# Weighting and summing the gathered expert rows on POOL instead of DVE

## The chip, the cores and the metric

The kernel runs on one core of a Trainium2 chip. The metric is the device time of one execution in microseconds (us). The kernel before takes 605.56 us, the median of three runs (603.11, 605.56 and 606.71 us).

## The reference, cut to what matters

The input is 8 sequences of 512 tokens with 128 features, 4096 tokens in all. Three blocks are added to it in turn: half of a mixture-of-experts layer, a recurrent layer (a minGRU with a causal convolution), and half of the same mixture-of-experts layer again. Each block works on the layer-normalised input.

```python
x = x + 0.5 * ffn(layernorm(x))      # mixture of experts, first time
x = x + attn(layernorm(x))           # convolution, gates, scan over time, down projection
x = x + 0.5 * ffn(layernorm(x))      # mixture of experts, second time
```

In the mixture of experts each token goes to the two experts with the highest router probability; its result is the sum of the two experts' outputs, each multiplied by the token's normalised score for that expert. A token whose expert is full takes the output of a fallback network instead. This change concerns the step that fetches the two output rows of every token, weights them, and adds them to the residual.

## The kernel before, in words

A token tile is 128 tokens, one on each partition, so there are `NT` = 32 tiles. A batch is one sequence, `TB` = 4 tiles. The residual stays in SBUF as `x_res` [128, 32, 128] in float32.

**First mixture of experts.** DVE and PE route the tokens. POOL scatters the normalised rows to their slots in `slot_rows` in HBM by indirect DMA (L495). PE, ACT and DVE then work through `NG` = 40 groups of 256 slots: PE transposes a group, multiplies it by the first expert matrix (L1199 to L1201), ACT applies the gelu (L649), PE multiplies by the second matrix (L1210), DVE adds the bias (`take_y`, L947), and ACT stores the result back to `slot_rows`. DVE also splits each group's transposed input into a high and a low part (`take_x`, L925 and L927). At `LAST` = 32 comes the branch for overflowing tokens.

**Gathering.** When enough groups are stored, `rows_for_norm(b)` on POOL fetches the rows of batch b. For each of the two experts of a token (`k`) and each of the four tiles (`t`) it issues one indirect DMA (L511) into `yg[b % 2]`, eight in all, and each adds to the semaphore `yg_in[b % 2][k]`. There are two such buffers, so from b = 2 on POOL first waits until `joined` says that batch b - 2 has been taken. The weights `half_w` [128, 2, 32] hold half of the token's score.

**Taking.** `take(b)` on DVE waits for the rows, and makes eight passes (`add_rows`, L988), each a scalar_tensor_tensor on one 128x128 tile: `x_res = yg * half_w + x_res`. A semaphore `join_step` stands between the four passes of the first expert and the four of the second; the last pass raises `joined`. DVE then computes the statistics for the next layer norm (`norm_stats`, L759 and L764).

**Where takes stand on DVE.** The order of the work on DVE is written out by hand. `take(0)` and `take(1)` stand in the loop over groups of the first mixture of experts, behind `take_y` of groups 34 and 36 (`EARLY`). The other six stand in the loop over batches of the recurrent layer. One turn b of that loop is: `scale_x(b + 1)` (L1013 to L1021, the layer norm's scale), `recur(b - 1)` (`invert` L1040 to L1044, `terms` L1048 and L1050, `scans` L1055, `mix` L1062 and L1068), `totals(b)` (L1035), `take(b + 2)`, `add_out(b - 2)` (L1079), `candidates(b)` (L1029). In the same loop ACT normalises the next batch (`normalise`, L588) between the two halves of `silus` (L681), which needs `scale_x`; PE runs the convolution (L1264), the down projection (L1294), the z projection (L1271, which waits for the two `silus`), the gates (L1282) and the transposes of the next batch (L1254).

**The second mixture of experts** fetches its rows with `rows_for_out` and adds them with `join_out`, which still calls `add_rows`. It is not touched.

POOL's queue holds, in this order: constants, scatters of the first layer, the products `gate_w` (L537) and `conv_up` (L542) and the rows of the bias (L553 to L560), the eight `rows_for_norm`, the scatters of the second layer, the eight `rows_for_out`.

Of the kernel before, what the change touches and what calls it, by code (L numbers as in the profile page):

```python
# [22 lines left out]
ALU = mybir.AluOpType  # L23
AX_X = mybir.AxisListType.X

P = 128
B, S, D = 8, 512, 128
T = B * S
NT = T // P
TB = S // P  # L30
E, TOP_K, I = 8, 2, 512
# [46 lines left out]
def macaron(nc, x, par, rows, w_ffn, w_up, w_down, out):  # L78
    ctx = ExitStack()
    with ctx:  # L80
        def sb(name, shape, dt=F32):
            return ctx.enter_context(nc.sbuf_tensor(name, shape, dt))

        def sem(name):
            return ctx.enter_context(nc.semaphore(name))
# [33 lines left out]
        x_res = sb("x_res", [P, NT, D])  # L119
# [47 lines left out]
        half_w = sb("half_w", [P, 2, NT])  # L167
# [5 lines left out]
        yg = [sb(f"yg{s}", [P, 2, TB, D]) for s in range(2)]  # L173
# [128 lines left out]

        yg_in = [[sem(f"yg_in{s}_{k}") for k in range(TOP_K)] for s in range(2)]
        joined = sem("joined")
        join_step = sem("join_step")
        moe = [MoeSems(m) for m in range(2)]
        a_norm = NormSems(lambda name: sem(f"a_{name}"))
# [116 lines left out]
        def _(po):  # L424
# [79 lines left out]
            def wait_rows(m, b):  # L504
                n = po.value_load(need[0:1, b:b + 1], min_val=1, max_val=NG + 1)
                po.wait_ge(progress, n + m * (NG + 1))
                hold()

            def fetch_row(m, b, k, t, dst, landed):
                i = b * TB + t  # L510
                po.indirect_dma_start(  # L511
                    out=dst[:, t, :], out_offset=None, in_=slot_rows[0:NST * P, :],
                    in_offset=bass.IndirectOffsetOnAxis(ap=back[:, k, i:i + 1], axis=0),
                ).then_inc(landed, 16)

            def rows_for_norm(b):
                wait_rows(0, b)
                if b >= 2:
                    po.wait_ge(joined, b - 1)
                for k in range(TOP_K):  # L520
                    for t in range(TB):
                        fetch_row(0, b, k, t, yg[b % 2][:, k], yg_in[b % 2][k])

            def rows_for_out(b):
                wait_rows(1, b)
                for k in range(TOP_K):
                    if b >= 2:
                        po.wait_ge(yg_in[b % 2][k], landed_by(1, b - 2))
                    for t in range(TB):
                        fetch_row(1, b, k, t, back_rows[b * TOP_K + k], yg_in[b % 2][k])  # L530
# [33 lines left out]
            for b in range(B):  # L564
                rows_for_norm(b)
# [174 lines left out]
        def _(dv):  # L740
# [15 lines left out]
            def norm_stats(nm, b, s):  # L756

                for t in range(TB):
                    ins = dv.bn_stats(stats[s][:, t, :], x_flat[:, bass.ds((b * TB + t) * D, D)])  # L759
                ins.then_inc(nm.stat_step, 1)  # L760
                dv.wait_ge(nm.stat_step, b + 1)
                hold()
                for t in range(TB):
                    ins = dv.bn_aggr(mv4[s][:, t, :], stats[s][:, t, :])  # L764
                ins.then_inc(nm.mv, 1)
# [153 lines left out]
            def moe_stage(m):  # L919
# [47 lines left out]
                for n in range(NG):  # L967
                    if m == 0 and n + 2 < E:
                        split_w(n + 2)
                    if n + 2 < NG:  # L970
                        take_x(n + 2)
                    take_y(n)
                    if n == LAST - 1:
                        dv.wait_ge(fb_known, m + 1)
                        count = dv.value_load(fb_count[m][0:1, 0:1], min_val=0, max_val=FB_SLOTS)
                        fallback(dv, count, fb_group)
                    if m == 0 and n in EARLY:
                        take(EARLY.index(n))
                    if m and n in EARLY:
                        join_out(EARLY.index(n))  # L980
                    if m == 0 and n == NG - 3:
                        scale_x(0)
            def add_rows(y, k, b):

                for t in range(TB):
                    i = b * TB + t
                    xt = x_flat[:, bass.ds(i * D, D)]
                    ins = dv.scalar_tensor_tensor(xt, y[:, t, :], half_w[:, k, bass.ds(i, 1)], xt, ALU.mult, ALU.add)  # L988
                return ins
# [7 lines left out]

            def take(b):
                s = b % 2
                for k in range(TOP_K):  # L1000
                    dv.wait_ge(yg_in[s][k], (b // 2 + 1) * TB * 16)
                    if k:
                        dv.wait_ge(join_step, b + 1)
                    add_rows(yg[s][:, k], k, b).then_inc(joined if k else join_step, 1)
                dv.wait_ge(joined, b + 1)
                norm_stats(a_norm, b, s)

# [83 lines left out]
            for b in range(B):  # L1091
                if b + 1 < B:
                    scale_x(b + 1)
                if b:
                    recur(b - 1)
                if b == B - 1:
                    route_stats(1, 0)
                totals(b)
                if b + 2 < B:
                    take(b + 2)  # L1100
                if b >= 2:
                    add_out(b - 2)
                candidates(b)
# [243 lines left out]
```

## Time and profile before

| | |
|---|---|
| three runs | 603.11, 605.56, 606.71 us; median 605.56 us |
| profiled execution | 602.78 us, of which the span from first to last instruction is 600.9 us |
| mean granted TensorE clock | 0.925 of full speed |
| busy share of the span | PE 79%, DVE 55%, ACT 49%, POOL 44% |
| the chain that ended last, by engine | PE 51%, DVE 22%, POOL 9%, ACT 3% |
| first mixture of experts, recurrent loop, second one | about 60 to 208 us, 208 to 350 us, 375 to 601 us |

The profile comes from one execution. Busy shares are averages over stages with different limits, so the stage is read first (busy time in stretches), then the order of instructions inside one turn of its loop (timeline), then who waits for whom. Starts are in us from the start of the span. In a timeline a line with "x8" is eight instructions in a row; the time beside it runs from the start of the first to the end of the last, and the bracket at the end is the idle time of the engine ahead of it with what ended it.

### The profile page before, as it was taken

What the parts mean: (1) busy time and instruction counts of PE and PEld (TensorE: products, weight loads), DVE (VectorE), ACT (ScalarE), POOL (GpSimd) and SP (SyncE); (2) the same over time, 40 slices, a digit from 0 to 9 for tenths busy, and PEclk for the clock granted to TensorE, in tenths of its full rate; (3) what the DMA queues carried; (4) which work ended last, traced back from release to release, by engine and by line L of the source; (5) the groups of instructions that cost most, each with busy time, mean ns of one, the idle gap of its engine ahead of it and who ended that gap; (6) DMA issues with size and microseconds to landing.
All of it is one profiled execution on the core that took longest, in us unless ns stands there. A gap on an engine that the chain in (4) does not pass through costs nothing.

```text
span 600.9 us, 9546 instructions
## 1 busy us (share of the span) xinstructions
PE 473.7 (79%) x3135; PEld 397.9 (66%) x3142; DVE 331.1 (55%) x982; ACT 294.4 (49%) x610; POOL 265.1 (44%) x306
## 2 busy tenths in 40 slices
PE   0660999999999799999999847517999999979800
PEld 0660899999998644554545437407999999959800
DVE  4576553333335419999999997673323333314552
ACT  2551344444444588888889765303444444434300
POOL 3057777777002705553100000767776627330274
PEclk9999999999999999999999966556999999999955
DMA  9995343434323301111000000113343434422342
GB/s 267 285 365 183 99 136 123 127 92 124 91 73 86 88 4 35 36 31 26 15 1 1 0 1 2 53 44 106 111 132 114 120 98 123 115 70 64 103 123 72
DMA packets 77362, 56.13 MB, mean 93 GB/s; under 512 B 7424, under 2 KB 70784, under 8 KB 77184
## 3 DMA queue, kind: packets, MB, share of 16 engines
q1 hardware_dynamic: 46816, 27.96, 15.7%
q0 software_dynamic: 8192, 16.79, 9.6%
q10 hardware_dynamic: 22304, 10.75, 6.0%
q8 instruction: 26, 0.43, 0.3%
q14 instruction: 24, 0.20, 0.1%
HBM read 27.56 MB, written 27.92 MB: 92 GB/s over the span
## 4 chain that ended last, share of the span: by engine, by line
PE 51%; DVE 22%; POOL 9%; issue 8%; DMA 5%; ACT 3%; POOLq 0%; DVEq 0%; SPq 0%; ACTq 0%
PE bank L1210 21%; POOL slot_rows L495 6%; PE bank L1199 6%; PE bank L1200 6%; PE bank L1201 6%; DVE x_res L988 3%; PE bank L1186 3%; DMA total<-slot_rows 2%; PE bank L1264 2%; DVE stats L759 2%; POOL sig_i L511 2%; DVE scan L1055 2%; PE bank L1282 2%; DMA seed<-slot_rows 2%; ACT xn L588 1%
## 5 line engine op out<-in xcount | busy, mean ns | idle before, releaser
L947 DVE TENSOR_TENSOR y_rot<-bank,r_sb 128x256 f32<-128x256 f32 x80 | 33.9, 424 | 165.9 <-PE bank L1210 165.9
L649 ACT ACTIVATE fgt<-bank,p_sb 128x256 f32<-128x256 f32 x160 | 63.0, 475 | 108.9 <-PE bank L1201 108.8
L511 POOL DMA_INDIRECT yg<-slot_rows,back x64 | 63.9, 998 | 96.1 <-DVE x_res L988 76.7
L649 ACT ACTIVATE cand<-bank,p_sb 128x256 f32<-128x256 f32 x160 | 63.0, 475 | 82.4 <-PE bank L1201 82.4
L1199 PE MATMUL bank<-x_hi,w_hi 128*128 128x256 f32 x320 | 98.5, 308 | 3.2 <-DVE x_lo L927 3.2
L495 POOL DMA_INDIRECT slot_rows<-xn,sure x40 | 39.7, 993 | 125.6 <-DVE sure L845 113.1
L1200 PE MATMUL bank<-x_lo,w_hi 128*128 128x256 f32 x320 | 91.2, 285 | 0.0
L1201 PE MATMUL bank<-x_hi,w_lo 128*128 128x256 f32 x320 | 91.0, 284 | 0.0
L1210 PE MATMUL bank<-w_two,fgt 128*128 128x128 f32 x640 | 78.0, 275 | 1.1 <-ACT fgt L649 1.1
L1210 PE MATMUL bank<-w_two,cand 128*128 128x128 f32 x640 | 78.0, 275 | 0.5 <-ACT cand L649 0.5
L1210 PEld LDWEIGHTS bank<-w_two,fgt 128*128 128x128 f32 x640 | 74.8, 192 | 1.3 <-issue 1.3
L1210 PEld LDWEIGHTS bank<-w_two,cand 128*128 128x128 f32 x640 | 74.8, 192 | 0.7 <-DVE y_rot L947 0.7
L1199 PEld LDWEIGHTS bank<-x_hi,w_hi 128*128 128x128 f32 x320 | 62.3, 195 | 4.3 <-DVE x_lo L927 3.8
L1200 PEld LDWEIGHTS bank<-x_lo,w_hi 128*128 128x128 f32 x320 | 63.0, 197 | 0.0
L1201 PEld LDWEIGHTS bank<-x_hi,w_lo 128*128 128x128 f32 x320 | 62.1, 194 | 0.0
L1264 PE MATMUL bank<-xnT,conv_up 128*128 128x512 f32 x128 | 58.0, 597 | 0.0
L1282 PE MATMUL bank<-act,gate_w 128*128 128x512 f32 x96 | 43.9, 593 | 0.1
L925 DVE CAST x_hi<-bank 128x256 fp32r<-128x256 f32 x80 | 33.3, 416 | 14.9 <-PE bank L1186 13.9
L1264 PEld LDWEIGHTS bank<-xnT,conv_up 128*128 128x128 f32 x128 | 23.6, 190 | 26.4 <-issue 26.4
L1186 PE MATMUL bank<-ident,total 128*128 128x128 f32 x80 | 17.5, 304 | 25.8 <-DMA total<-slot_rows 24.6
L927 DVE TENSOR_TENSOR x_lo<-bank,x_hi 128x256 fp32r<-128x256 f32 x80 | 34.0, 424 | 2.7
L1282 PEld LDWEIGHTS bank<-act,gate_w 128*128 128x128 f32 x96 | 17.6, 190 | 20.1 <-issue 17.3
(218 smaller groups left out, 814.1 us busy)
## 6 DMA issues: line engine op xcount, KB each, us to landing
slot_rows<-y_rot ACTq DMA_DIRECT2D x80, 128.0 KB, 2.7
slot_rows<-zeros SPq DMA_DIRECT2D x2, 2560.0 KB, 15.8
total<-slot_rows SPq DMA_DIRECT2D x40, 128.0 KB, 2.3
seed<-slot_rows SPq DMA_DIRECT2D x40, 128.0 KB, 2.4
x_res<-x SPq DMA_DIRECT2D x4, 512.0 KB, 6.4
w_two<-w_ffn SPq DMA_DIRECT2D x8, 256.0 KB, 9.2
out<-x_res SPq DMA_DIRECT2D x8, 256.0 KB, 2.3
slot_rows<-zeros SPq DMA_DIRECT2D x1, 1408.0 KB, 16.2
```

The costliest lines, as they stand in the source:

```text
L495: po.indirect_dma_start(out=slot_rows, out_offset=bass.IndirectOffsetOnAxis(ap=idx[:, i:i + 1], axis=0), in_=xn_all[i // TB][:, i % TB, :] ...
L511: po.indirect_dma_start(out=dst[:, t, :], out_offset=None, in_=slot_rows[0:NST * P, :], in_offset=bass.IndirectOffsetOnAxis(ap=back[:, k, ...
L649: ac.activation(hT[s][:, c, :], ps_h[s][c], ACT.Gelu, bias=p_sb[:, C_B1 + e * NI + c:C_B1 + e * NI + c + 1]).then_inc(q.gelu_done, 1)
L927: return dv.tensor_tensor(lo, x, hi, ALU.subtract)
L947: dv.tensor_tensor(y_sb[s], ps_y[s], b2[:, e * D:(e + 1) * D].unsqueeze(1).to_broadcast([P, GT, D]), ALU.add).then_inc(q.y_ready, 1)
L1186: ins = pe.transpose(ps_x[s][:, t * P:(t + 1) * P], xg[u][:, t, :], ident[:])
L1199: pe.matmul(ps_h[s][c], hi, x_hi[s][:], start=True, stop=False)
L1200: pe.matmul(ps_h[s][c], hi, x_lo[s][:], start=False, stop=False)
L1201: pe.matmul(ps_h[s][c], lo, x_hi[s][:], start=False, stop=True).then_inc(q.up_done, 1)
L1210: ins = pe.matmul(ps_y[s][:, t, :], hT[s][:, c, t * P:(t + 1) * P], w_two[e][:, c * D:(c + 1) * D], start=(c == 0), stop=(c == NI - 1))
L1264: pe.matmul(ps_c[c][:], conv_up[:, k, c * P:(c + 1) * P], xnT[s][:, k:k + S], start=(k == 0), stop=False)
L1282: pe.matmul(dst[:], gate_w[:, j, c, :], act[b % NACT][:, c, :], start=True, stop=True).then_inc(a_gate, 1)
```

## The change

POOL, behind its eight gathers of a batch, waits for the rows, multiplies the 128x512 rows of each expert in place by the weights (two products, the weight repeated along the features), and adds the second expert's rows to the first's. That sum raises `join_step`. DVE waits for `join_step` and adds the sum to `x_res` in a single 128x512 tensor_tensor. The products are made in place in `yg`.

```diff
         joined = sem("joined")
+        weighed = sem("weighed")
         join_step = sem("join_step")
...
             def rows_for_norm(b):
...
                 for k in range(TOP_K):
                     for t in range(TB):
                         fetch_row(0, b, k, t, yg[b % 2][:, k], yg_in[b % 2][k])
+                y = yg[b % 2]
+                for k in range(TOP_K):
+                    po.wait_ge(yg_in[b % 2][k], (b // 2 + 1) * TB * 16)
+                    po.tensor_tensor(y[:, k], y[:, k], half_w[:, k, b * TB:(b + 1) * TB].unsqueeze(2).to_broadcast([P, TB, D]),
+                                     ALU.mult).then_inc(weighed, 1)
+                po.wait_ge(weighed, (b + 1) * TOP_K)
+                po.tensor_tensor(y[:, 0], y[:, 0], y[:, 1], ALU.add).then_inc(join_step, 1)
...
             def take(b):
                 s = b % 2
-                for k in range(TOP_K):
-                    dv.wait_ge(yg_in[s][k], (b // 2 + 1) * TB * 16)
-                    if k:
-                        dv.wait_ge(join_step, b + 1)
-                    add_rows(yg[s][:, k], k, b).then_inc(joined if k else join_step, 1)
+                xb = x_res[:, b * TB:(b + 1) * TB, :]
+                dv.wait_ge(join_step, b + 1)
+                dv.tensor_tensor(xb, xb, yg[s][:, 0], ALU.add).then_inc(joined, 1)
                 dv.wait_ge(joined, b + 1)
                 norm_stats(a_norm, b, s)
```

## Rows read from the trace of the kernel before

**Rows 1.** Busy time of each engine in the recurrent loop.

```profile
core 0: us, PE busy (x) PEld busy (x) DVE busy (x) ACT busy (x) POOL busy (x), PEclk, DMA share, GB/s
...
222.00:330.00 108.00, 103.60 (x334) 52.71 (x338) 103.67 (x218) 91.76 (x137) 33.47 (x32) 1.00 0.08 20
```

**Rows 2.** Timeline of DVE, from one take of the recurrent loop to the next.

```profile
257.49 2.37 DVE L988 SCALAR_TENSOR_TENSOR x_res<-yg,half_w,x_res 128x128 f32<-128x128 f32 x8
259.89 0.87 DVE L759 BATCH_NORM_STATS2 stats<-x_res 128x6 f32<-128x128 f32 x4
...
261.77 1.28 DVE L1029 SCALAR_TENSOR_TENSOR cand<-bank,sig_h 128x512 f32<-128x512 f32 x2
...
269.55 2.34 DVE L1055 TENSOR_TENSOR_SCAN scan<-fgt,drive 128x512 f32<-128x512 f32 x2
...
272.70 1.28 DVE L1068 TENSOR_TENSOR act<-act,zs 128x512 f32<-128x512 f32 x2
273.91 1.22 DVE L1035 TENSOR_TENSOR total<-sig_f,sig_i 128x1024 f32<-128x1024 f32 x1
275.05 1.13 DVE L988 SCALAR_TENSOR_TENSOR x_res<-yg,half_w,x_res 128x128 f32<-128x128 f32 x4
```

**Rows 3.** Waits of PE, 256.35 to 309.15 us: us in total, times, longest.

```profile
PE bank L1271 <- ACT act L681: 2.1, 3, 0.9
```

**Rows 4.** Groups by line and shape: a full-width operation of DVE on two tensors.

```profile
L1068 DVE TENSOR_TENSOR act<-act,zs 128x512 f32<-128x512 f32 x16 | 10.3, 682 | 0.0
```

**Rows 5.** Timelines of PE and DVE at the two early takes.

```profile
187.18 2.37 DVE L988 SCALAR_TENSOR_TENSOR x_res<-yg,half_w,x_res 128x128 f32<-128x128 f32 x8
...
191.81 0.39 PE L1199 MATMUL bank<-x_hi,w_hi 128*128 128x256 f32 x1 [1.41 <-DVE x_lo L927]
...
200.25 0.38 PE L1199 MATMUL bank<-x_hi,w_hi 128*128 128x256 f32 x1 [1.58 <-DVE x_lo L927]
```

**Rows 6.** Groups by line and shape: POOL's products of two tensors.

```profile
L542 POOL TENSOR_TENSOR conv_up<-wup_sb,r_sb 128x256 f32<-128x256 f32 x4 | 2.8, 741 | 0.0
L537 POOL TENSOR_TENSOR gate_w<-gate_mask,p_sb 128x128 f32<-128x128 f32 x6 | 2.2, 402 | 1.6 <-DMA slot_rows<-drive,goal 1.6
```

**Rows 7.** Timeline of POOL: gathers of batches 0 and 1, 2, 4, and the last of 7.

```profile
129.62 1.04 POOL L511 DMA_INDIRECT yg<-slot_rows,back  x1 [1.72 <-ACTq L620]
...
148.47 0.95 POOL L511 DMA_INDIRECT yg<-slot_rows,back  x1 [0.30 <-issue]
189.83 0.94 POOL L511 DMA_INDIRECT yg<-slot_rows,back  x1 [40.41 <-DVE x_res L988]
...
226.33 0.94 POOL L511 DMA_INDIRECT yg<-slot_rows,back  x1 [16.77 <-DVE x_res L988]
...
230.08 1.41 POOL L511 DMA_INDIRECT yg<-slot_rows,back  x1 [0.31 <-issue]
...
234.34 1.53 POOL L511 DMA_INDIRECT yg<-slot_rows,back  x1 [0.30 <-issue]
236.17 0.95 POOL L511 DMA_INDIRECT yg<-slot_rows,back  x1 [0.30 <-issue]
...
286.44 1.45 POOL L511 DMA_INDIRECT yg<-slot_rows,back  x1 [0.30 <-issue]
```

**Rows 8.** The tile yg: time from issue to landing of the gathers.

```profile
DMA to landing us min/median/max: 2.5/2.6/3.9
```

**Rows 9.** Timeline of DVE, beside the gathers of batches 4 and 7.

```profile
228.96 0.17 DVE L1017 TENSOR_SCALAR y_err<-y_err 128x4 f32<-128x4 f32 x1
...
233.22 0.69 DVE L1048 TENSOR_SCALAR fgt<-ninp 128x1024 f32<-128x1024 f32 x1
...
285.25 0.69 DVE L1048 TENSOR_SCALAR fgt<-ninp 128x1024 f32<-128x1024 f32 x1
```

**Rows 10.** Timelines of POOL and DVE while POOL makes its products.

```profile
120.53 2.82 POOL L542 TENSOR_TENSOR conv_up<-wup_sb,r_sb 128x256 f32<-128x256 f32 x4
...
121.39 0.42 DVE L947 TENSOR_TENSOR y_rot<-bank,r_sb 128x256 f32<-128x256 f32 x1 [2.28 <-PE bank L1210]
```

## The prediction

> **What bounds the kernel.** I read the busy time by stretch first, then a turn of the recurrent loop in order of time, then the waits in it. Between 222 and 330 us DVE is busy for 103.67 of 108 us [rows 1], the only such stretch, and it holds six of the eight takes. From one take to the next (257.49 to 275.05) pass 17.56 us [rows 2], and DVE's operations in it stand back to back. So DVE sets the pace, but PE is just behind: in the same turns it waited 2.1 us in 3 waits for ACT's silu [rows 3], 0.7 us a turn. A turn cannot fall below 17.56 - 0.7 = 16.9 us for long. The two early takes lie in the experts' stage, which PE sets: behind each take PE stood for 1.41 and 1.58 us waiting for DVE's split of the next input [rows 5], as DVE was late from its eight passes. All takes are thus on the path, the early ones up to PE's stall and the later ones up to PE's slack.
>
> **What goes.** The eight passes take from 257.49 to the first statistics at 259.89, 2.40 us [rows 2]. One DVE operation on two 128x512 SBUF tensors takes 0.68 us [rows 4]; with the 0.03 us behind it, 0.71. DVE saves 1.69 us a take. The early takes return PE's whole stalls, 1.41 + 1.58 = **-3.0 us** (each is below 1.69). The six later ones are worth 6 x 1.69 = **-10.1 us** as long as DVE remains the slower; where it doesn't, PE's 0.7 a turn caps it.
>
> **What is added on POOL.** Two products and a sum of 128x512 per batch. POOL's products cost 402 ns for 128 columns and 741 for 256 [rows 6], 2.65 ns a column, so 1.4 us for 512: 4.2 us a batch. POOL has room. Its eight gathers run from 226.33 to 237.1, 10.8 us, and begin 0.27 us after a take [rows 7]; the last row lands 2.6 us after its issue, 3.9 at worst [rows 8]. So a sum is ready some 18 us, with waits 21, after the take that freed its buffer, and is needed two turns after it, 32 us or more. The batches 0 and 1 were gathered from 129.62 to 149.4 and POOL then idled 40.41 us [rows 7]; the two rounds of arithmetic and landing (about 6 us each, the second behind the first) end near 162, 25 us ahead of the take at 187.18 [rows 5]. I cost POOL's own time at nothing. If that cover were gone, DVE would stand at `join_step` for the lack.
>
> **The added waits.** POOL now stands at `yg_in` and `weighed`; behind them in its queue are only the next batch's gathers, which wait for the previous take anyway, and after the last batch the scatters of the second layer, which wait for its routing. DVE waits for `join_step` instead of two `yg_in`. `join_step` counts one per batch as before, so the second layer, SP's stores and ACT see the same counts. No DMA is added or moved past another; the gathers of batch 3 begin behind batch 2's arithmetic, some 5 us later, with their take a turn and more away.
>
> **What the two engines do to each other.** This is the term that decides. The rows show that POOL and DVE get in each other's way. A gather takes 0.95 us, but the one issued at 230.08 took 1.41, and the one at 234.34 took 1.53 [rows 7]; each starts 1.12 us after a DVE operation with one SBUF tensor and two constants, at 228.96 and 233.22 [rows 9]. Six such gathers stand in the loop, all 1.12 to 1.19 us behind such an operation, the last at 286.44 behind 285.25. The delay, 0.46 to 0.58 us, is near the 0.69 of the longer one, which looks like waiting for the other to finish and not like sharing. Against it: gathers beside DVE's two-tensor operations kept 0.95, and DVE's bias sum kept its 0.42 us while POOL multiplied [rows 10]; but that sum has one operand in PSUM. No row shows POOL reading two SBUF tensors beside DVE doing the same, so a POOL operation may cost DVE between 0 and its own 1.4 us (below nothing is excluded: it takes no work off DVE beyond what is counted). The gathers that waited are nearest in kind, so I take whole operations.
>
> Where they fall: with 1.69 us gone, and counted from the start of a take, the scans run from 10.4 to 12.7 us, mix to 14.8, the total to 15.9, where the next take begins; then come statistics and candidates, some 3 us that read one SBUF tensor each [rows 2]. POOL's gathers end at 11.8, so the two products (the second not before the last row has landed, near 13.6) meet scans and mix: 2 x 1.4 us. The sum follows when DVE, thus delayed, is near its next take: it either costs 1.4 or falls beside the statistics and costs nothing, 0.7 in the middle. That makes **3.5 us a turn**, between 2.8 and 4.2. Only four batches pay it: batches 4 to 7, gathered behind takes 2 to 5. Those of 0 and 1 are summed beside DVE operations that read PSUM, and those of 2 and 3 (gathers from about 188 and 203) while DVE sits idle ahead of the loop. So 4 x 3.5 = **+14.0 us**. And after the last of these turns PE's floor counts once more, as a turn without POOL would need 15.9 on DVE and 16.9 on PE: **+1.0 us**.
>
> The Trainium skill, in "SBUF — State Buffer", section "Who interferes with whom", has a rule that speaks against this change: a DVE instruction with two SBUF inputs contends with a GpSimd instruction that reads SBUF, and whoever is first holds the shared ports for its whole instruction while the other fully blocks. By that rule no part of a POOL operation beside two-tensor work is free, and a turn would pay up to 4.2 us or more instead of my 3.5. The trace agrees as to one-tensor operations of DVE (0.46 to 0.58 us on a gather); no run here shows it yet for two-tensor ones.
>
> **Sum.** -3.0 - 10.1 + 14.0 + 1.0 = +1.9 us. On the profiled execution, 602.78 us (span 600.9), that makes 604.7; its time lies 2.8 us under the median of 605.56, and against the median the forecast is **607.5 us**: the cost on DVE's path eats the saving. With 2.8 to 4.2 us a turn it is 604.7 to 610.3. A measurement of this kernel tells about 0.5%, 3.0 us, from no change.
>
> **Rivals.**
> - *The engines don't disturb each other.* For it: [rows 10], and the untouched gathers beside two-tensor operations. DVE then needs 15.9 us a turn and PE's 16.9 sets the pace: five turns at 0.7, about 0.5 from the first, and the early 3.0 give -7.0, **598.6 us**. Chance 0.25.
> - *Every POOL operation stops DVE, and the change of hands costs as well.* Place: `mix` and `totals`, from the scans on. With 0.1 us for each change (an estimate: some three times the 0.03 us that stands between DVE's operations) three operations cost 4.5 us a turn: -12.1 + 18.0 = +5.9, **611.5 us**. It decides from 3.8 us a turn on (+3.1), where the result becomes measurably slower; break-even lies at 3.0. This is where the rule quoted above leads. For it: all of DVE's operations there read two SBUF tensors; against it: statistics and candidates may cover the sum. Chance 0.17.
> - *They share and don't block.* At half the price, 2.1 us a turn: -12.1 + 8.4 = -3.7, **601.9 us**. Against it: the gathers' delays look whole. Chance 0.08.
> - *The change doesn't do what it says*, as DVE waits at `join_step` for as long as it saved: about **605.6 us**. POOL would have to be 11 us later than worked out. Chance 0.02.
>
> **How the numbers follow.** The forecast has 0.48 (same 0.33, slower 0.15, since its range passes 608.6). Faster: 0.25 from the first rival and 0.05 from sharing, 0.30. Slower: 0.15 + 0.17 = 0.32. Same: 0.33 + 0.03 + 0.02 = 0.38. Cases of both signs hold much of the chance, so the range reaches from 597 (undisturbed, 598.6, less half the spread of the three runs shown) to 612.5; the likeliest case's own range is 604.7 to 610.3.
>
> **What would show it.** Right: L988's group on yg is gone, the new sum takes near 0.7 us, PE's stalls after the early takes are nearly gone, turns with POOL arithmetic last 18.7 to 20 us, the others near 16.9, and single scans or mix operations of DVE are longer by up to 1.4 us beside POOL's products. Wrong: DVE's operations keep their lengths and turns fall to 16.9 (first rival), or turns reach 20.4 (second). Idle time of DVE at `join_step` would make the prediction wrong in POOL's cover.

## The result and the profile after

The changed kernel takes 602.25 us (median of 14 runs, 600.38 to 604.33), the kernel before in the same comparison 606.24 (14 runs, 603.11 to 607.22). The ratio is 0.9954, 95% interval 0.9938 to 0.9970: faster by some 0.5% (the quotient of the two medians alone would be 0.9934, just outside that interval), where the forecast stood 0.3% on the slower side. The profiled execution took 601.28 us with a span of 599.5 (before 602.78 and 600.9), so it shows 1.5 of the 4.0 us between the medians; stretches inside the profile can be explained, the rest is within the spread of single executions (3.95 us).

Busy time in the recurrent loop, as in [rows 1]:

```profile
222.00:330.00 108.00, 103.46 (x334) 52.88 (x338) 103.44 (x176) 91.25 (x137) 49.51 (x44) 1.00 0.08 20
```

DVE has 42 instructions fewer and is as busy as before. What it no longer does came back as longer operations, and its timeline shows which. A line gives the start, how long the operation lasted, the engine, the line of the program and the operation; x2 is a pair.

```profile
186.74 0.68 DVE L1010 TENSOR_TENSOR x_res<-x_res,yg 128x512 f32<-128x512 f32 x1
...
197.27 1.37 DVE L1019 SCALAR_TENSOR_TENSOR y_err<-mv,rstd 128x4 f32<-128x4 f32 x1
...
199.27 0.95 DVE L1027 SCALAR_TENSOR_TENSOR nbias<-mv,rstd 128x4 f32<-128x4 f32 x1
...
221.26 0.68 DVE L1010 TENSOR_TENSOR x_res<-x_res,yg 128x512 f32<-128x512 f32 x1
...
225.05 0.16 DVE L1019 SCALAR_TENSOR_TENSOR y_err<-mv,rstd 128x4 f32<-128x4 f32 x1 [0.49 <-ACT rstd L727]
...
231.68 3.14 DVE L1061 TENSOR_TENSOR_SCAN scan<-fgt,drive 128x512 f32<-128x512 f32 x2
234.74 2.60 DVE L1068 TENSOR_SCALAR act<-act,p_sb,scan 128x512 f32<-128x512 f32 x2
237.26 1.28 DVE L1074 TENSOR_TENSOR act<-act,zs 128x512 f32<-128x512 f32 x2
...
255.49 1.52 DVE L1010 TENSOR_TENSOR x_res<-x_res,yg 128x512 f32<-128x512 f32 x1
...
270.68 3.19 DVE L1074 TENSOR_TENSOR act<-act,zs 128x512 f32<-128x512 f32 x2
...
303.57 2.34 DVE L1061 TENSOR_TENSOR_SCAN scan<-fgt,drive 128x512 f32<-128x512 f32 x2
305.82 0.98 DVE L1068 TENSOR_SCALAR act<-act,p_sb,scan 128x512 f32<-128x512 f32 x2
306.72 1.29 DVE L1074 TENSOR_TENSOR act<-act,zs 128x512 f32<-128x512 f32 x2
...
309.06 0.68 DVE L1010 TENSOR_TENSOR x_res<-x_res,yg 128x512 f32<-128x512 f32 x1
```

The turn from 303.57 on has no POOL arithmetic and gives the undisturbed lengths; the turn from 231.68 on has batch 4's, and its scans are 0.80 us longer and its first mix operations 1.62. The two tiny operations at 197.27 and 199.27 last 0.15 and 0.16 us elsewhere. POOL's timeline stands beside them:

```profile
197.56 1.05 POOL L527 TENSOR_TENSOR yg<-yg,half_w 128x512 f32<-128x512 f32 x1
199.16 1.04 POOL L527 TENSOR_TENSOR yg<-yg,half_w 128x512 f32<-128x512 f32 x1 [0.55 <-DMA yg<-slot_rows,back]
200.28 1.26 POOL L530 TENSOR_TENSOR yg<-yg 128x512 f32<-128x512 f32 x1
...
232.49 1.25 POOL L527 TENSOR_TENSOR yg<-yg,half_w 128x512 f32<-128x512 f32 x1
234.55 1.11 POOL L527 TENSOR_TENSOR yg<-yg,half_w 128x512 f32<-128x512 f32 x1 [0.81 <-DMA yg<-slot_rows,back]
235.73 1.33 POOL L530 TENSOR_TENSOR yg<-yg 128x512 f32<-128x512 f32 x1
...
254.47 2.00 POOL L527 TENSOR_TENSOR yg<-yg,half_w 128x512 f32<-128x512 f32 x1 [1.98 <-DMA yg<-slot_rows,back]
256.55 1.60 POOL L530 TENSOR_TENSOR yg<-yg 128x512 f32<-128x512 f32 x1
```

The y_err operation ends at 198.64, right behind POOL's product (198.61). POOL's product at 254.47 in turn meets DVE's total, which runs to 255.56, and lasts 2.00 us instead of 1.04. The holding goes both ways. Sharing at half speed would not give such lengths: a y_err of 0.15 us would then take some 0.3 us, not 1.37, and DVE's total would not keep its plain 1.21 us beside that product.

PE's stalls behind the early takes [rows 5] are gone: in its timeline the first product behind each take starts without idle time.

```profile
189.71 0.36 PE L1205 MATMUL bank<-x_hi,w_hi 128*128 128x256 f32 x1
...
196.65 0.37 PE L1205 MATMUL bank<-x_hi,w_hi 128*128 128x256 f32 x1
```

The groups of DVE over all of the loop, 215 to 345 us, give the whole bill. First the changed kernel, then the version without POOL's arithmetic (first experiment below), whose lengths are those of the kernel before (684 ns answers to the 682 of [rows 4]); the numbers behind the first bar are the total in us and the mean in ns.

```profile
L1061 DVE TENSOR_TENSOR_SCAN scan<-fgt,drive 128x512 f32<-128x512 f32 x14 | 18.0, 1326 | 0.2
L1068 DVE TENSOR_SCALAR act<-act,p_sb,scan 128x512 f32<-128x512 f32 x14 | 11.4, 857 | 0.0
L1074 DVE TENSOR_TENSOR act<-act,zs 128x512 f32<-128x512 f32 x14 | 10.9, 817 | 0.0
...
L1010 DVE TENSOR_TENSOR x_res<-x_res,yg 128x512 f32<-128x512 f32 x6 | 4.9, 820 | 0.0
```

```profile
L1057 DVE TENSOR_TENSOR_SCAN scan<-fgt,drive 128x512 f32<-128x512 f32 x14 | 16.4, 1212 | 0.2
L1070 DVE TENSOR_TENSOR act<-act,zs 128x512 f32<-128x512 f32 x14 | 9.0, 684 | 0.0
L1064 DVE TENSOR_SCALAR act<-act,p_sb,scan 128x512 f32<-128x512 f32 x14 | 6.8, 531 | 0.0
L1006 DVE TENSOR_TENSOR x_res<-x_res,yg 128x512 f32<-128x512 f32 x6 | 4.1, 684 | 0.0
```

1.6 + 4.6 + 1.9 + 0.8 = **8.9 us** for four batches, 2.2 a batch. By batch, from the timeline: 2.42 for batches 4 and 7, 1.51 for batch 5, whose sum fell beside statistics and cost nothing, and 2.58 for batch 6. More than half, the 4.6, fell on mix's first operation, which reads one tensor and two values per partition, a factor and a summand: not only operations on two tensors are held.

All experiments are read by the starts of take(0), take(2) and take(7) in DVE's timeline (in the kernel before 187.18, 223.68 and 310.28 us). They cut a profiled execution into an early stretch, the loop (five turns) and the rest of the span:

| version | median, us | ratio to before (95%) | early | loop | rest |
|---|---|---|---|---|---|
| before | 606.24 | | 36.50 | 86.60 | 290.6 |
| changed | 602.25 | 0.9954 (0.9938 to 0.9970) | 34.52 | 87.80 | 290.4 |
| no arithmetic | 596.69 | 0.9881 (0.9840 to 0.9922) | 33.36 | 81.73 | 289.9 |
| arithmetic behind the next take | 597.71 | 0.9890 (0.9847 to 0.9934) | 34.53 | 81.74 | 290.3 |
| each operation twice | 614.57 | 1.0166 (1.0129 to 1.0203) | 34.49 | 99.62 | 288.8 |
| memsets instead | 597.25 | 0.9869 (0.9823 to 0.9915) | 33.35 | 81.86 | 291.2 |
| batch 2 later too | 596.17 | 0.9842 (0.9814 to 0.9869) | 33.35 | 81.73 | 289.8 |
| products only | 604.32 | 0.9974 (0.9954 to 0.9994) | 34.49 | 84.88 | 293.1 |
| copies instead | 596.61 | 0.9847 (0.9813 to 0.9882) | 33.36 | 82.76 | 289.2 |
| early takes alone | 602.87 | 0.9953 (0.9930 to 0.9975) | 33.35 | 86.41 | 292.1 |
| products only, later | 600.53 | 0.9909 (0.9883 to 0.9936) | 33.35 | 81.73 | 295.3 |

The change gave back 2.0 us early, lost 1.2 in the loop and gave back 0.2 behind it; the first take started 0.4 earlier. Of the last column small differences say nothing: it spreads from 288.8 to 292.1 us among the versions that compute the whole output.

### The profile page after: what moved, and what is told of

Its sections match the earlier page's. It is cut to its first block, busy times and chain, and to the rows that moved or that the text cites. A ratio compares the mean times of both kernels' runs of the same rounds, so it can differ in the third digit from the quotient of the medians.

```text
span 599.5 us, 9506 instructions
## 1 busy us (share of the span) xinstructions
PE 474.2 (79%) x3135; PEld 397.6 (66%) x3142; DVE 330.4 (55%) x926; ACT 293.7 (49%) x610; POOL 294.7 (49%) x330
## 4 chain that ended last, share of the span: by engine, by line
PE 51%; DVE 17%; DMA 12%; POOL 8%; issue 8%; ACT 4%; POOLq 0%; DVEq 0%; SPq 0%; ACTq 0%
PE bank L1216 19%; PE bank L1205 5%; PE bank L1206 5%; PE bank L1207 5%; POOL slot_rows L496 5%; DMA total<-slot_rows 4%; DMA seed<-slot_rows 4%; PE bank L1270 3%; PE bank L1192 3%; PE bank L1288 3%; DMA slot_rows<-xn,sure 3%; POOL sig_i L512 2%; DVE scan L1061 2%; DVE stats L767 1%; ACT xn L596 1%
```

## The experiments

The diffs are against the changed kernel; the median of before beside a run lies between 605.07 and 606.18 us.

**No arithmetic on POOL.**

```diff
-                    po.tensor_tensor(y[:, k], y[:, k], half_w[...], ALU.mult).then_inc(weighed, 1)
-                po.wait_ge(weighed, (b + 1) * TOP_K)
-                po.tensor_tensor(y[:, 0], y[:, 0], y[:, 1], ALU.add).then_inc(join_step, 1)
+                po.sem_inc(join_step, 1)
```

> POOL gathers and waits for the rows, but makes no products and no sum; it only raises join_step, and DVE adds the unweighted rows of the first expert. The output leaves out the weights and the second expert's rows. Theory A (POOL's arithmetic holds DVE's operations back, 8.9 us in the four turns of the loop that have it): every DVE operation keeps its length of the kernel before, the five turns from take 2 to take 7 fall from 87.8 us to about 84.5 (PE's 16.9 a turn), and the time is some 6 us below the kernel before, near 599.5. Theory B (the turns are long because PE and ACT set them, and POOL's arithmetic costs nothing): 87.8 us stay, and the time stays near 602.5.

The loop fell to 81.73 us and the early stretch to 33.36: POOL's arithmetic costs the 6.1 and 1.2 us between this and the changed kernel (this version also hands on other values, but the fastest one below computes the whole output with the same two stretches). The loop came 2.8 us lower than the 84.5 expected. Its last three turns are 16.54 us each, and the chain that ended last runs there almost wholly over PE: that is the floor of a turn, 16.54 us and not 16.9.

**Arithmetic behind the next take.** Batches 4 to 7 wait for the take of batch b - 1, so that POOL works beside statistics and candidates.

```diff
                 y = yg[b % 2]
+                if b >= 4:
+                    po.wait_ge(joined, b)
```

> For batches 4 to 7 POOL waits with its arithmetic until the take before has finished, so that it falls beside DVE's statistics and candidates, which read one SBUF tensor. Same arithmetic, output complete. Theory A: scans, mix and total keep their lengths of the kernel before; the three operations (3.4 us) nearly fit into the 3.1 us window, the rest costs DVE up to 0.6 us a turn; the five turns fall to 84.5 to 86 us and the time to 599.5 to 601. Theory B: no difference from the changed kernel, 602.5. A third, C (any POOL operation on SBUF stops any DVE operation): the stops only move to statistics and candidates, 87 to 88 us, 602 to 603.

The same work, moved by some 6 us in the turn, and the loop is that of the version without it (81.74). The loop came lower than any of the three theories had it, as the floor is lower. So it is not POOL's work that costs, but what DVE does at that moment.

**Each operation twice.** Each POOL operation of batches 4 to 7 also runs into a spare tile.

```diff
+                    if b >= 4:
+                        po.tensor_tensor(spill[k][:], y[:, k], wb, ALU.mult).then_inc(spilled, 1)
...
+                if b >= 4:
+                    po.tensor_tensor(spill[2][:], y[:, 0], y[:, 1], ALU.add).then_inc(spilled, 1)
```

> For batches 4 to 7 each of POOL's products and the sum are made twice, once into a spare tile. Output complete. Theory A: DVE is held back about twice as long, 87.8 us become 94 to 98, and the time 608 to 612. Theory B: POOL has room for another 3.4 us a turn and is on nobody's path: 602.5.

The loop grew by 11.8 us for 12 more operations, 0.98 us each, nearly the 1.04 to 1.27 that one lasts; loop and time lie above the ranges expected. The groups of DVE over this longer loop, 215 to 358 us, columns as above:

```profile
L1069 DVE TENSOR_TENSOR_SCAN scan<-fgt,drive 128x512 f32<-128x512 f32 x14 | 18.8, 1383 | 0.2
L1082 DVE TENSOR_TENSOR act<-act,zs 128x512 f32<-128x512 f32 x14 | 16.4, 1211 | 0.0
L1049 DVE TENSOR_TENSOR total<-sig_f,sig_i 128x1024 f32<-128x1024 f32 x8 | 14.0, 1752 | 13.8 <-ACT sig_i L718 13.8
```

The two-tensor operations in reach are held in turn, the total now too (1752 ns on average instead of 1224).

**POOL only writes.** Three memsets of 128x1024 (nearly all of 0.95 to 0.98 us) stand where the three operations stood; the rows stay unweighted and the second expert's are left out.

```diff
-                    po.tensor_tensor(y[:, k], y[:, k], half_w[...], ALU.mult).then_inc(weighed, 1)
+                    po.memset(spill[:], 0.0).then_inc(weighed, 1)
...
-                po.tensor_tensor(y[:, 0], y[:, 0], y[:, 1], ALU.add).then_inc(join_step, 1)
+                po.memset(spill[:], 0.0).then_inc(join_step, 1)
```

> In place of its arithmetic POOL fills a spare tile three times per batch (128x1024, about 1.1 us each), at the same places: it writes SBUF and reads none. The output leaves out the weights and the second expert's rows. If only reading beside DVE's second tensor counts: scans, the two-tensor part of mix and the total keep their lengths, only the one-tensor products of DVE (fgt, the first pair of mix) may grow; turns near 17, time 599 to 601. If any work of POOL on SBUF stops DVE's two-tensor operations: they grow by 0.6 to 1.1 us each as in the changed kernel, time 602 to 604.

The groups of DVE in the loop:

```profile
L1061 DVE TENSOR_TENSOR_SCAN scan<-fgt,drive 128x512 f32<-128x512 f32 x14 | 16.4, 1212 | 0.2
...
L1068 DVE TENSOR_SCALAR act<-act,p_sb,scan 128x512 f32<-128x512 f32 x14 | 9.3, 707 | 0.0
L1074 DVE TENSOR_TENSOR act<-act,zs 128x512 f32<-128x512 f32 x14 | 9.0, 682 | 0.0
```

Scans and two-tensor products keep their lengths beside a POOL that writes; only mix's first operation, with one tensor and two values per partition (707 instead of 531 ns), is held. That cost is 2.5 us on DVE, and the loop does not show it (81.86), as the floor of 16.54 us a turn swallows it: DVE's idle time ahead of the totals is 2.4 us shorter than in the version without arithmetic (14.4 instead of 16.8). The time came under the 599 to 601 expected.

**Copies instead.** As before, with POOL copying 128x512 rows (one tensor read, one written).

```diff
+                    po.tensor_copy(spill[:], y[:, k]).then_inc(weighed, 1)
...
+                po.tensor_copy(spill[:], y[:, 1]).then_inc(join_step, 1)
```

> In place of its products and the sum POOL makes three copies of 128x512 into a spare tile: one tensor read, one written. The output leaves out the weights and the second expert's rows. If any reading by POOL stops DVE's two-tensor operations for POOL's whole operation, scans, mix and total are lengthened by what a copy takes (0.6 to 0.9 us each), loop 83 to 86, time 597 to 601. If it takes two tensors on POOL's side, the loop stays near 81.7 us but for DVE's one-tensor products, as in the run in which POOL only writes.

DVE's timeline beside the copies of batch 5 (three, of 0.71, 0.84 and 0.95 us, from 250.54 on):

```profile
250.77 1.22 DVE L1069 TENSOR_SCALAR act<-act,p_sb,scan 128x512 f32<-128x512 f32 x2
251.91 1.69 DVE L1075 TENSOR_TENSOR act<-act,zs 128x512 f32<-128x512 f32 x2
253.53 1.62 DVE L1042 TENSOR_TENSOR total<-sig_f,sig_i 128x1024 f32<-128x1024 f32 x1
```

Undisturbed they last 0.98, 1.28 and 1.22 us. So one tensor read by POOL is enough to hold a two-tensor operation; writing alone isn't. On DVE that makes 3.9 us over the groups of the loop, of which the loop (82.76, just under the 83 to 86 expected) shows 1.0, for the same floor.

**Products only.** The products stay, the sum goes; the second expert's rows are left out.

```diff
-                po.tensor_tensor(y[:, 0], y[:, 0], y[:, 1], ALU.add).then_inc(join_step, 1)
+                po.sem_inc(join_step, 1)
```

> POOL makes the two products at the places of the change, but no sum. The output leaves out the second expert's rows. Theory A: each product costs the operation of DVE that meets it what is left of its 1.05 us, some 0.7 to 1.0 us, so the loop is between that without arithmetic (81.7 us) and that of the change (87.8 us): turns with products 16.9 to 17.6, loop 83 to 85, time 597 to 600. If the sum alone were what hurts, 81.7 us and 596.5; if the products alone, 87 to 88.

The loop came as expected: 84.88 us, 3.2 above the version without arithmetic. On DVE the products cost more than the loop shows:

```profile
L1061 DVE TENSOR_TENSOR_SCAN scan<-fgt,drive 128x512 f32<-128x512 f32 x14 | 18.8, 1383 | 0.2
L1041 DVE TENSOR_TENSOR total<-sig_f,sig_i 128x1024 f32<-128x1024 f32 x8 | 10.6, 1323 | 13.8 <-ACT sig_i L710 13.8
L1068 DVE TENSOR_SCALAR act<-act,p_sb,scan 128x512 f32<-128x512 f32 x14 | 9.6, 724 | 0.0
```

Against the version without arithmetic that is 2.4 us on scans, 0.8 on totals (9.8 there) and 2.8 on the first mix operations, 6.0 for eight products or 0.75 each. Of the 8.9 us of the changed kernel this leaves 2.9 for the sums. The time did not come as expected: the rest of the span is 293.1 us. The timeline of PE shows a place in the second layer where it waits for rows that it is about to transpose. First the changed kernel, then this one:

```profile
434.77 0.44 PE L1192 MATMUL bank<-ident,total 128*128 128x128 f32 x2 [2.49 <-DMA total<-slot_rows]
```

```profile
435.32 0.69 PE L1192 MATMUL bank<-ident,total 128*128 128x128 f32 x2 [5.06 <-DMA total<-slot_rows]
```

**Products only, later.** The same output, with the products moved as in the fastest version.

> Edit: the two products without the sum, as in the run with products alone, but both moved away from DVE's two-tensor work as in the fastest version (batch 2 behind scale_x(0), batches 4 to 7 behind the next take). It leaves out the second expert's rows, so it computes the same output as the run with products alone. That run took 604.3 us where its loop (84.88 us from take 2 to take 7) let 597 to 600 be expected; the excess lies behind take 7. Theory A, the excess comes with the data (other values reach the second layer, which routes and fetches by them): the loop falls to 81.7 to 82.0 us as in the fastest version, but from take 7 to the end it again takes about 293 us, and the time is 598.5 to 601.5. Theory B, the excess came with the order in time (where POOL's products stood in the loop): the stretch behind take 7 is 289 to 291 us as in the other runs, and the time is 595.5 to 597.5, that of the fastest version.

The loop is 81.73 us, and the rest of the span is again long, 295.3 us, with the same wait:

```profile
432.43 0.69 PE L1196 MATMUL bank<-ident,total 128*128 128x128 f32 x2 [5.17 <-DMA total<-slot_rows]
```

So the excess goes with the values that reach the second layer, not with where POOL's products stand: Theory A. The medians say the same: this version lies 4.4 us above the fastest one, whose early stretch and loop it shares. The longer wait is only part of the excess. Counted from take 7, PE's wait ends 2.6 us later than in the fastest version (128.47 instead of 125.86 us), and the granted clock falls while PE stands: it is 1.00 of full speed (2.4 GHz) up to 430 us and 0.50 (1.2 GHz) from 432.43 to 436.43. In the fastest version it is 1.00 before, in and after the wait of 2.09 us. PE's next transposes of such rows come 5.95 us after these instead of 3.45, which is 2.5 us more. In the run before, with the products in their old place, the clock is 0.50 for some 2 us and 1.25 us go that way. Why these values make PE wait longer wasn't tried further. The three other versions with altered values all hand on the same ones, the first expert's rows without weights, and don't show it.

**Early takes alone.** Batches from 2 on are taken as in the kernel before.

```diff
+                if b >= 2:
+                    return
                 y = yg[b % 2]
```

> Only the takes 0 and 1 use POOL's sum; the other six are the eight passes of the kernel before. Output complete. The early takes alone are worth PE's two stalls: from take 0 to take 2 pass 33.4 us instead of 36.5 (POOL has no arithmetic beside scale_x(0) here), the loop keeps its 86.6 us, time 602 to 603, 3 us below the kernel before. If the early takes were worth nothing, 605; if they are worth only the 2 us that the changed kernel shows, 603 to 604.

The early stretch returns 3.15 us by itself, and the loop keeps its length (86.41). In the changed kernel 1.17 of it is lost again, and the timeline of ACT there names the place: normalising batch 0 waits for the nbias that POOL's products of batch 2 held up.

```profile
200.35 1.65 ACT L596 ACTIVATE xn<-x_res,nbias,rstd 128x128 f32<-128x128 f32 x4 [1.06 <-DVE nbias L1027]
```

**Batch 2 later too.** The wait of the second experiment, and batch 2's products behind the scale of batch 0.

```diff
+                if b == 2:
+                    po.wait_ge(a_norm.scale, 1)
+                if b >= 4:
+                    po.wait_ge(joined, b)
```

> As the run with the sums behind the take, and in addition POOL waits with the arithmetic of batch 2 until DVE's first scale (scale_x(0)) is done. Output complete. Theory A (POOL's arithmetic stops DVE's two-tensor operations): the 1.5 us that DVE's 128x4 operation in scale_x(0) took beside POOL's product falls back to 0.15 us; from take 0 to take 2 pass about 33.4 us as without arithmetic, not 34.5; the loop stays at 81.7 us; the time is 1 us below that run, 596 to 597, ratio to the kernel before about 0.987. Theory B (the 1.2 us between take 0 and take 2 are the run's variation): no change, 34.5 us.

Both losses are gone: 33.35 and 81.73 us. It computes the whole output in 596.17 us, 1.6% under the kernel before, and its interval (0.9814 to 0.9869) lies clear of the changed kernel's. The timelines of its DVE and of its POOL in one turn:

```profile
238.87 0.69 DVE L1014 TENSOR_TENSOR x_res<-x_res,yg 128x512 f32<-128x512 f32 x1
239.59 0.87 DVE L771 BATCH_NORM_STATS2 stats<-x_res 128x6 f32<-128x128 f32 x4
240.61 0.38 DVE L776 BATCH_NORM_AGGREGATE mv<-stats 128x2 f32<-128x6 f32 x4
240.90 1.25 DVE L1039 SCALAR_TENSOR_TENSOR cand<-bank,sig_h 128x512 f32<-128x512 f32 x2
242.32 0.72 DVE L1023 SCALAR_TENSOR_TENSOR y_err<-mv,rstd 128x4 f32<-128x4 f32 x1 [0.16 <-ACT rstd L731]
...
249.39 2.34 DVE L1065 TENSOR_TENSOR_SCAN scan<-fgt,drive 128x512 f32<-128x512 f32 x2
251.66 0.99 DVE L1072 TENSOR_SCALAR act<-act,p_sb,scan 128x512 f32<-128x512 f32 x2
```

```profile
239.64 2.04 POOL L531 TENSOR_TENSOR yg<-yg,half_w 128x512 f32<-128x512 f32 x2 [5.47 <-DVE x_res L1014]
241.75 1.27 POOL L534 TENSOR_TENSOR yg<-yg 128x512 f32<-128x512 f32 x1
```

POOL's three operations run from 239.64 to 243.02 beside statistics (one SBUF tensor) and candidates (one operand in PSUM). Only y_err, the first with two SBUF operands, stands still until POOL is done (0.72 us instead of 0.15, which the floor of the turn hides); scans and mix have their plain lengths.

## Why the prediction was wrong

- **What bounds the kernel** held. DVE set the loop's pace, PE and ACT were just behind: without POOL's arithmetic a turn is 16.54 us, where 16.9 was worked out from [rows 2, 3]. The +1.0 for that floor did not come: the turn behind the last POOL arithmetic lasts 15.80 us (293.26 to 309.06), DVE's own pace.
- **The early takes** (-3.0 us) held by themselves: 3.15 us. Missed was the term that costs POOL's batches 2 and 3 nothing, since DVE "sits idle ahead of the loop". `scale_x(0)` is not idle, is two-tensor work, and is waited for: +1.17 us.
- **The saving at the later takes** held in size: one operation of 0.68 us. Five of the six lie in the loop and are worth 5 x 1.69 = 8.45. The sixth stands in a turn without POOL work, and of it the rest of the span shows only 0.2 us. Some 0.6 goes to a longer wait of DVE for ACT's seed (1.25 us instead of 0.60); 1.1 is still there well into the second layer, where PE's wait for rows ends 125.71 us behind take 7 instead of 126.80. What takes it after that is not shown.
- **That the two engines hold each other up, where, and by whole operations** held in kind. The places named (scans, mix; the sum there or free beside statistics) are the places found, and so, once, is the take itself (1.52 us instead of 0.68). But the rows that whole operations were read from did not show them: the two DVE operations of [rows 9] had ended, at 229.13 and 233.91, before the gathers at 230.08 and 234.34 that they were said to hold had started. Why those gathers are longer stays open. That whole operations were the right kind is shown by y_err (1.37 us) and by POOL's product of 2.00 us; reading it from the gathers was partly luck.
- **The price of it, +14.0 us, is the step that failed**; it measured 8.9, 2.2 us a turn, under the lower end of 2.8. Two things made it too dear. One operation was priced at 1.4 us by drawing the line of [rows 6] on to 512 columns; undisturbed a product took 1.04 to 1.06 and a sum 1.26 to 1.28. With these, the same working (two products and half a sum) gives 2.75 a turn, 11.0 in all, and that alone takes 3 of the 5.1 us. The second is that a product costs DVE less than its own length, 0.75 us by the run with products only, so that the products were priced at 11.2 us and cost 6.0. The sums were priced at 2.8 and cost 2.9, by two errors that cancel: three of the four were paid and not half of them, at about 1 us each and not 1.4. Why part of an operation is free is not isolated by a run; the likely reading, from which 0.7 to 1.0 us a product were expected there, is that it begins beside an operation of DVE already under way, so that DVE waits only for what is left. POOL was at work for 3.69 us on batch 4 (1.25, 1.11 and 1.33), and DVE lost 2.42. The trace also has 0.49 us of DVE waiting for ACT's rstd in the first turn, which the sum didn't have.

In the loop the terms meet: -8.45 + 8.9 + 0.5 is +0.9, and 1.2 was measured; the rest was not traced (one small operation lasts 0.26 us instead of 0.17). With 8.9 instead of 14.0 the forecast would have been 602.4 against the median, but that it then meets the measured 602.25 is luck: the same sum says -3.2 us, the two profiles differ by 1.4, since 1.17 early and most of the sixth saving are missing, and the medians by 4.0.

The first rival, with no disturbance, gave 598.6; the version without arithmetic, which shows what it would have been, took 596.69. The rival of sharing without blocking gave 601.9 with 2.1 us a turn, the nearest number of all, and its mechanism is not the one found: operations stand still and are not slowed (y_err and POOL's product above). Its half price and the 2.2 us measured agree by chance.

The Trainium skill, in "SBUF — State Buffer", section "Who interferes with whom", says that a two-input DVE instruction contends with a GpSimd one that reads SBUF, not with one that only writes. The runs agree in both halves: copies held the total for 1.62 instead of 1.22 us, memsets left it at 1.22. Its "fully blocks" agrees with y_err's 1.37 us. The 4.2 us a turn or more that the prediction worked out from it did not come: 2.2.

## What to carry to other kernels

Moving work from DVE to POOL pays by where POOL's instructions fall, not by how much work they are: here the same three operations cost DVE 8.9 us beside scans and mix, and beside statistics and candidates only up to 0.6 us a turn, which the loop does not show; one added wait moved them. Before such a move, list for the moment at which the other engine's inputs are ready what DVE is doing then and how many SBUF tensors each operation reads, the tiny ones too. Counting tensors is not enough: mix's first operation, with one tensor and two values per partition, was held most (4.6 of the 8.9 us). And price an operation at the size at which it will run: a line drawn on from smaller sizes made the product a third too dear.

## What the runs showed of the hardware

- A 128x4 operation of DVE that lasts 0.15 us took 1.37 beside a POOL product that reads SBUF; it ended 0.03 us behind it.
- POOL's 128x512 product with a weight repeated along the free dimension (1.04 us) is shorter than its sum of two plain tensors (1.27; which of the two differences does it was not tried) and lies far below twice the 741 ns of 256 columns in [rows 6].
- What holds DVE depends on what POOL does with SBUF: reading one tensor holds two-tensor operations (a total of 1.22 us took 1.62 beside copies), and writing alone holds only mix's first operation, with one tensor and two values per partition (531 to 707 ns on average over the loop).
- With other values in the first layer's result PE waited for one group of rows in the second layer 5.1 to 5.2 us instead of 2.1 to 2.7, and the granted clock fell in that wait from 1.00 to 0.50 of full speed, for 4 us behind it in one of the two versions and 2 us in the other; behind the shorter waits it stayed at 1.00 (fastest version, 2.09 us; kernel before, 2.73).
